# Moving evacuations to ScalarE and the normalisation and residual add to GpSimd in a pipelined attention

**Profile.** How to read it: one execution, slowest core, us unless ns; L and a number is a source line. 1 busy time by engine, 2 the same in 40 slices (tenths; PEclk the granted TensorE clock), 3 DMA queues, 4 the chain that set the end, 5 groups by cost and what they waited for, 6 DMA issues and landing times.

```text
span 234.7 us, 5963 instructions
## 1 busy us (share of the span) xinstructions
PE 205.9 (88%) x1734; PEld 106.1 (45%) x1734; DVE 194.4 (83%) x776; ACT 142.4 (61%) x255; POOL 106.4 (45%) x211
## 2 busy tenths in 40 slices
PE   0599999988858998898799999999989999999993
PEld 0567758475312232333343333433334334579663
DVE  5779979618799979999999999999999988927711
ACT  2253563615156767786778887688877796850540
POOL 3544323103757838677634364345433686403000
PEclk9999999999955569999999999999999999999999
DMA  6652200753335402633211122022200023201411
GB/s 186 162 171 101 92 0 0 268 155 116 135 137 199 142 3 71 204 120 90 67 36 50 57 68 69 2 68 68 69 2 2 1 86 101 89 3 43 139 45 45
DMA packets 21055, 20.33 MB, mean 87 GB/s; under 512 B 2086, under 2 KB 19884, under 8 KB 21036
## 3 DMA queue, kind: packets, MB, share of 16 engines
q1 hardware_dynamic: 20208, 19.57, 26.7%
q10 hardware_dynamic: 828, 0.53, 0.8%
HBM read 12.52 MB, written 7.37 MB: 85 GB/s over the span
## 4 chain that ended last, share of the span: by engine, by line
PE 62%; DVE 14%; issue 7%; POOL 6%; DMA 5%; ACT 3%; SPq 2%; ACTq 0%; DVEq 0%; POOLq 0%
PE PS L925 16%; PE PS L867 11%; PE PS L821 10%; PE PS L799 7%; PE PS L891 7%; DVE PS L1160 6%; DMA x_sb<-in_L_attn_x 2%; ACT PT L709 2%; PE PS L909 2%; DVE nmax L1160 2%; PE PS L950 2%; PE PS L787 1%; DVE xn L1068 1%; DMA k_rows<-kp 1%; PE PS L846 1%
## 5 line engine op out<-in xcount | busy, mean ns | idle before, releaser
L1160 DVE CUSTOM_DVE_ANT_0 PS<-PS,causal 128x512 f32<-128x512 f32 (+3 forms) x256 | 116.1, 527 | 11.2 <-PE PS L867 11.1
L709 ACT ACTIVATE PT<-PS 128x512 f32<-128x512 f32 x160 | 85.2, 595 | 17.1 <-PE PS L891 16.0
L594 POOL TENSOR_SCALAR_AFFINE_SELECT PT<-PT 128x512 f32<-128x512 f32 x64 | 40.3, 645 | 48.9 <-ACT PT L709 48.7
L867 PE MATMUL PS<-kb,qb 48*128 48x512 bf16 (+3 forms) x256 | 55.7, 324 | 5.7 <-DVE nmax L1160 3.4
L891 PE MATMUL PS<-qb,kb 51*128 51x128 bf16 (+3 forms) x256 | 54.1, 316 | 3.9 <-ACT PT L709 2.8
L925 PE MATMUL PS<-PT,v_st 128*32 128x256 f32 (+2 forms) x640 | 51.9, 401 | 0.0
L867 PEld LDWEIGHTS PS<-kb,qb 48*128 48x128 bf16 x256 | 18.2, 97 | 41.8 <-DVE nmax L1160 25.8
L1160 DVE DVE_READ_ACCUMULATOR2_ANT nmax<- 128x1 f32 x256 | 35.9, 140 | 0.0
L507 POOL TENSOR_TENSOR rstd<-var_eps,mhalf 128x4 f32<-128x4 f32 x12 | 12.3, 1022 | 45.9 <-DVE var_eps L1058 45.3
L821 PEld LDWEIGHTS PS<-w2e,hT 128*128 128x128 f32 x256 | 30.0, 192 | 2.0 <-issue 1.8
L821 PE MATMUL PS<-w2e,hT 128*128 128x128 f32 x256 | 30.6, 275 | 0.0
(11 more groups left out here) (92 smaller groups left out, 195.9 us busy)
## 6 DMA issues: line engine op xcount, KB each, us to landing
even_bc<-even_rows SPq DMA_DIRECT2D x8, 512.0 KB, 3.7
qb<-q_rows SPq DMA_DIRECT2D x32, 96.0 KB, 2.3
kb<-k_rows SPq DMA_DIRECT2D x32, 96.0 KB, 2.4
q_rows<-qp SPq DMA_DIRECT2D x4, 384.0 KB, 2.6
k_rows<-kp SPq DMA_DIRECT2D x4, 384.0 KB, 2.7
x_sb<-in_L_attn_x SPq DMA_DIRECT2D x4, 256.0 KB, 5.5
q_rows<-qp SPq DMA_DIRECT2D x4, 256.0 KB, 2.9
k_rows<-kp SPq DMA_DIRECT2D x4, 256.0 KB, 3.1
```

Source lines behind the costliest of these rows:

```text
L594: pool.affine_select(out=part, in_=part, compare_op=ALU.is_ge, fill=0.0, base=0, pattern=[[0, 4], [1, P]], channel_multiplier=-1).then_inc ...
L709: act.activation(PT[:, j % 2, c * 512:(c + 1) * 512], e_bank(j, c), ACT.Exp).then_inc(exp_done, 1)
L867: return pe.matmul(dst, rows_of(qb, hh, j, ROWS)[:, i * P:w], rows_of(kb, hh, j, ROWS)[:, 0:w])
L1160: return dve.tensor_tensor_reduce(out=src, in0=src, in1=causal[:, T - src.shape[1]:T], scale=-1.0, scalar=-NEG, op0=ALU.add, op1=ALU.min, ...
```

**Old kernel.**

- median of 3 runs: 235.64 us (235.1 to 235.67)
- profiled execution, its own time: 236.38 us
- its span in the trace: 234.7 us
- TensorE matmul busy: 205.9 us, 88%
- VectorE busy: 194.4 us, 83%
- ScalarE busy: 142.4 us, 61%
- GpSimd busy: 106.4 us, 45%

**Reference program.**

```python
def attn(x, w_attn, b_attn, w_proj, b_proj):
    q, k, v = jnp.split(x @ w_attn + b_attn, 3, axis=-1)      # 16 heads of 8
    q, k, v = heads(q), heads(k), heads(v)
    attn = jnp.einsum('bhqd,bhkd->bhqk', q, k) / sqrt(8)
    attn = jax.nn.softmax(jnp.where(causal, attn, -jnp.inf), axis=-1)
    y = jnp.einsum('bhqk,bhkd->bhqd', attn, v)
    return y.transpose(0, 2, 1, 3).reshape(B, T, C) @ w_proj + b_proj

x = x + 0.5 * ffn(layernorm(x))
x = x + attn(layernorm(x))        # x1 -> x2
x = x + 0.5 * ffn(layernorm(x))
```

**Change tried.** ScalarE copies the turned heads (Y, with their denominators) and the projections (PROJ) from PSUM to SBUF, in the space of two weight buffers that are no longer used. GpSimd multiplies the copied heads by the reciprocals and adds the residual stream to the copied projection, and VectorE keeps the reciprocals, read from the copy two chunks later than before. The last batch's two pairs and its projection, behind the loop, stay on VectorE. One of GpSimd's bias adds (add_bproj) moves behind the last step of batch 1, ScalarE's loop starts at batch 2 with batch 1 written out, and the statistics of the first batch behind the loop wait for that batch alone.

```diff
--- before.py
+++ after.py
@@ -130,10 +130,13 @@
         nmax_p = sb("nmax_p", [P, NT, 2, 3, 2], BF16)
         nmaxT = sb("nmaxT", [12, 2, T], BF16)
         yT_raw = sb("yT_raw", [P, T])
-        rden = sb("rden", [P, NT, 8])
+        rden = sb("rden", [P, 2, NT, 8])
         y_all = sb("y_all", [P, NT, C])
 
         yT = sb("yT", [P, T])
+
+        p_out = w1_raw[:, :, :]
+        yq_out = w2_raw[:, 0:NT * 8 * (HD + 1)].rearrange("p (i h d) -> p i h d", i=NT, h=8)
 
 
 
@@ -210,10 +213,12 @@
         y_evac = sem("y_evac")
         yq_done = sem("yq_done")
         rden_ok = sem("rden_ok")
+        yq_ok = sem("yq_ok")
         y_norm = sem("y_norm")
         yT_done = sem("yT_done")
         yT_ok = sem("yT_ok")
         proj_done = sem("proj_done")
+        p_evac = sem("p_evac")
         x2_ok = sem("x2_ok")
         stored = sem("stored")
         held = sem("held")
@@ -342,14 +347,13 @@
                 if at:
                     b2, q = at[0], 4 * at[0] + at[1]
                     if was == "Y":
-                        return [(y_norm, pair(*at) + 1)]
+                        return [(yq_ok, pair(*at) + 1)]
                     if was == "M":
                         return [(mT_ok, q + 1)]
                     if was == "YT":
                         return [(yT_ok, b2 + 1)]
                     if was == "PROJ":
-
-                        return [(s_max, S_CHUNKS * (4 * step + QUADS - 1) + before_part(QUADS - 1, was) + 1)]
+                        return [(p_evac, b2 + 1)]
                     return [(s_max, S_CHUNKS * q + int(was[1:]) + 1)]
 
         def split(eng, b, full, parts, rest, done, evac, steps):
@@ -594,15 +598,32 @@
                     pool.affine_select(out=part, in_=part, compare_op=ALU.is_ge, fill=0.0, base=0,
                                        pattern=[[0, 4], [1, P]], channel_multiplier=-1).then_inc(p_masked, 1)
 
+            def normalise(b, j):
+
+                n = pair(b, j)
+                pool.wait_ge(yq_ok, n + 1)
+                pool.wait_ge(rden_ok, n + 1)
+                dst = y_all[:, :, 8 * (j // 2) * HD:8 * (j // 2 + 1) * HD].rearrange("p i (h d) -> p i h d", d=HD)
+                pool.tensor_tensor(dst, yq_out[:, :, :, 0:HD],
+                                   view(rden[:, n % 2, :, :], [[8, NT], [1, 8], [0, HD]]), ALU.mult).then_inc(y_norm, 1)
+
+            def add_x1(b):
+
+                pool.wait_ge(p_evac, b + 1)
+                pool.wait_ge(bproj_added, b + 1)
+                pool.tensor_tensor(tiles(x2_sb, b), p_out, tiles(x1_sb, b), ALU.add).then_inc(x2_ok, 1)
+
             pool.wait_ge(v_ok, B)
             pool.wait_ge(vst_set, 3)
 
             def attention(b, steps=range(QUADS)):
                 for j in steps:
-                    for n, step in ((1, split_max), (2, stage_v), (2, mask_p)):
+                    for n, step in ((1, split_max), (2, stage_v), (4, normalise), (2, mask_p)):
                         at = back(b, j, n)
-                        if at:
+                        if at and (step is not normalise or j % 2 == 1):
                             step(*at)
+                    if j == QUADS - 1 and back(b, j, 4):
+                        add_x1(back(b, j, 4)[0])
 
 
             split_max(0, 0)
@@ -612,14 +633,19 @@
             for n, (b, j) in enumerate(((0, 2), (0, 3), (1, 0), (1, 1), (1, 2))):
                 split_max(*back(b, j, 1))
                 stage_v(*back(b, j, 2))
+                if n == 3:
+                    normalise(*back(b, j, 4))
                 for half in range(2):
                     mask_p(*back(b, j, 2), [0] if half == 0 else [1, 2, 3])
                     if n < 3:
                         part, step = next(late)
                         part(pool, B - 1, [step])
-                    else:
-                        add_bproj(2 * (n - 3) + half)
+                    elif n == 3 and half == 1:
+                        add_bproj(0)
+                    elif n == 4:
+                        add_bproj(1 + half)
             attention(1, [3])
+            add_bproj(B - 1)
             with pool.Fori(2, B) as b:
                 attention(b)
 
@@ -722,22 +748,45 @@
                 act.wait_ge(pv_done, 4 * b + j + 1)
                 act.activation(yT_raw[:, :], y_ps, ACT.Copy).then_inc(y_evac, 1)
 
+            def yq_rows(b, j):
+
+                n = pair(b, j)
+                act.wait_ge(yq_done, n + 1)
+                if j % 4 == 3:
+
+                    act.wait_ge(y_norm, n)
+                yq = ring_bank(b, j, "Y").rearrange("p (i h d) -> p i h d", i=NT, h=8)
+                act.activation(yq_out, yq[:, :, :, 0:HD + 1], ACT.Copy).then_inc(yq_ok, 1)
+
+            def proj_out(b):
+                act.wait_ge(proj_done, b + 1)
+                need(act, x2_ok, b)
+                act.activation(p_out, ring_bank(b, QUADS - 1, "PROJ").rearrange("p (i c) -> p i c", i=NT), ACT.Copy
+                               ).then_inc(p_evac, 1)
+
             def proj_rows(b):
                 act.wait_ge(yT_done, b + 1)
                 act.activation(yT[:, :], ring_bank(b, QUADS - 1, "YT"), ACT.Copy).then_inc(yT_ok, 1)
 
             def attention(b, steps=range(QUADS)):
                 for j in steps:
-                    for n, step, args in ((2, exps, (range(0, 4),)), (1, max_rows, ()), (2, exps, (range(4, 6),)),
-                                          (QUADS, proj_rows, ()), (2, exps, (range(6, 8),)), (3, y_out, ()),
+                    for n, step, args in ((2, exps, (range(0, 2),)), (QUADS, yq_rows, ()), (2, exps, (range(2, 4),)),
+                                          (1, max_rows, ()), (2, exps, (range(4, 6),)), (QUADS, proj_rows, ()),
+                                          (2, exps, (range(6, 8),)), (QUADS, proj_out, ()), (3, y_out, ()),
                                           (2, exps, (range(8, 10),))):
                         at = back(b, j, n)
-                        if step is proj_rows:
+                        if step is yq_rows:
+                            if at and j % 2 == 1 and not (isinstance(b, int) and b == B):
+                                step(*at)
+                        elif step in (proj_rows, proj_out):
                             if at and j == QUADS - 1:
                                 step(at[0])
                         elif at and not (step is y_out and at[1] % 2 == 0):
                             step(*at, *args)
-            over_batches(act, attention)
+            attention(0)
+            attention(1)
+            with act.Fori(2, B) as b:
+                attention(b)
 
 
             attention(B, [0])
@@ -1170,16 +1219,23 @@
                     last = top(1, c - 8 + 2, bank[:, 256:512])
                 last.then_inc(s_max, 1)
 
+            def denominators(b, j):
+
+                n = pair(b, j)
+                dve.wait_ge(yq_ok, n + 1)
+                dve.reciprocal(rden[:, n % 2, :, :], yq_out[:, :, :, HD]).then_inc(rden_ok, 1)
+
             def normalise(b, j):
-
 
                 n = pair(b, j)
                 dve.wait_ge(yq_done, n + 1)
+                dve.wait_ge(y_norm, n)
                 yq = ring_bank(b, j, "Y").rearrange("p (i h d) -> p i h d", i=NT, h=8)
-                dve.reciprocal(rden[:, :, :], yq[:, :, :, HD]).then_inc(rden_ok, 1)
+                dve.reciprocal(rden[:, n % 2, :, :], yq[:, :, :, HD]).then_inc(rden_ok, 1)
                 dve.wait_ge(rden_ok, n + 1)
+                yq = ring_bank(b, j, "Y").rearrange("p (i h d) -> p i h d", i=NT, h=8)
                 dst = y_all[:, :, 8 * (j // 2) * HD:8 * (j // 2 + 1) * HD].rearrange("p i (h d) -> p i h d", d=HD)
-                dve.tensor_tensor(dst, yq[:, :, :, 0:HD], view(rden[:, :, :], [[8, NT], [1, 8], [0, HD]]), ALU.mult
+                dve.tensor_tensor(dst, yq[:, :, :, 0:HD], view(rden[:, n % 2, :, :], [[8, NT], [1, 8], [0, HD]]), ALU.mult
                                   ).then_inc(y_norm, 1)
 
             def proj(b):
@@ -1192,10 +1248,8 @@
                 for j in steps:
                     here, four = back(b, j, 0), back(b, j, 4)
                     for c in range(S_CHUNKS):
-                        if four and j % 2 == 1 and c == before_part(j, "Y"):
-                            normalise(*four)
-                        if four and j == QUADS - 1 and c == before_part(j, "PROJ"):
-                            proj(four[0])
+                        if four and j % 2 == 1 and c == before_part(j, "Y") + 2:
+                            denominators(*four)
                         if here:
                             maxima(*here, c)
 
@@ -1229,8 +1283,9 @@
                 attention(b)
 
 
+            dve.wait_ge(x2_ok, 1)
+            ln_statistics(2, 0, x2_sb)
             dve.wait_ge(x2_ok, B - 1)
-            ln_statistics(2, 0, x2_sb)
             ln_statistics(2, 1, x2_sb)
             normalised(2, 0, x2_sb)
             ln_statistics(2, 2, x2_sb)
```

**After the run.** Run time went up by 3.5%.

The changed kernel takes 243.57 us (median of 4 runs, 242.66 to 245.62) against 235.65 us: a ratio of 1.0348, 95% interval 1.032 to 1.0377. It is 7.9 us slower. The profiled execution took 245.62 us, with a span of 243.9 us.

The account below looks back on a forecast made before the run. It took TensorE and VectorE as both nearly full in the attention. The terms -2.3 + 1.5 + 2.5 gave +1.7 us, cut to +1.1 us, hence 236.7 us, range 233.0 to 239.5.

Parts of the forecast that it names:

- time taken from VectorE: Attention, three batches: two multiplies and the residual add leave VectorE, 4.6 us in all, about half counted, -2.3 us.
- later turned heads: Turned output heads (YT) start about 0.5 us later behind GpSimd's multiply; +1.5 us for three batches.
- adds in front of the split: Batch ends: GpSimd's residual adds and one bias add before the maxima's split, 5.1 us, perhaps half hidden; +2.5 us.
- an earlier split: VectorE's relief lets the split of the maxima start earlier, so the sum of +1.7 us is cut to +1.1 us.
- TensorE bounds, VectorE almost: Attention: TensorE 23.57 and VectorE 24.47 of 25 us busy; VectorE time counts only where TensorE waits for it.
- 147.30 plus 0.73, 0.35 and 0.64 us: YT's start: chunk 3's maxima begin at 147.30, last 0.73, then reciprocals 0.35, multiply 0.64; given as about 148.8 us.
- the ring of PSUM banks: Batch ends: the ring and VectorE's saved time hide perhaps half of the adds' 5.1 us, so 2.5 us remain.
- ScalarE's copies are free: Attention: the copies put on ScalarE fall into its idle time and cost nothing.
- GpSimd's price: GpSimd's multiply of the heads estimated at 0.64 us, half of the 1.281 us of a 128x512 add.
- no slack: Last mask's end at 154.07 us to the maxima's transposes at 155.42 us: no slack between but the split itself.

**Why the prediction had the sign right and the size wrong.**

The main cause of the 7.9 us is the place of two adds in GpSimd's order. In every step of the attention TensorE transposes the row maxima, and GpSimd first has to split them into three bf16 terms. Right before this split, at the end of each batch, GpSimd now adds the residual stream (1.28 us), and at the first batch end also a bias (1.26 us). TensorE, whose next instruction needs the split, waited 2.29, 1.16 and 1.19 us, and around the longest of these waits its clock fell to 1.2 GHz for a while. With the bias adds alone put back to their old places the kernel took 239.54 us instead of 243.57; with the residual add also moved into GpSimd's idle time it took 236.38 us, 1.0028 times the kernel before. In ratios to the kernel before, 1.0348, 1.0152 and 1.0028, the bias add with the clock is worth some 4.6 us (4.0 us by the medians), the residual add in front of the split 2.9 us, and all the rest 0.7 us.

The terms of the prediction beside what the runs showed. The lengths are read between the transposes of the maxima in the traces, but for the clock, which is in the median:

| term | predicted, us | shown, us |
|---|---|---|
| time taken from VectorE | -2.3 | -0.6 |
| later turned heads | +1.5 | +1.1 |
| adds in front of the split | +2.5 | +4.65 |
| an earlier split | -0.6 | none seen |
| TensorE's clock | not in the sum | some +2.8 |

Point by point:

- **TensorE bounds, VectorE almost: right.** The prediction held that time taken from VectorE counts only where TensorE waits for it. Between 100 and 200 us VectorE's waits for scores were 2.2 us before and 14.0 us after; with all the work moved and no add in front of a split at a batch end they were still 6.4 us.
- **Half of VectorE's 4.6 us gained, 2.3 us: too much.** With the adds out of the way and everything moved, the kernel was still 0.28% above the kernel before. Its steps show one gain, 7.54 to 7.23 us in one step of the second batch, and the same again in the third, 0.6 us together. The later turned heads cost more than that. With the normalisation alone moved the kernel took 236.47 us; moving the residual add as well, into GpSimd's idle time, showed no gain (236.38 us).
- **The turned heads (the normalised outputs that TensorE transposes for the projection) start 0.5 us later: right in size, by luck in part.** They began 2.10 us after the transposes of the maxima instead of 1.63, and that step took 0.46 us longer; the three batch ends together 1.1 us. But the prediction's own terms, 147.30 plus 0.73, 0.35 and 0.64 us, give 149.02 us and not 148.8, 0.87 us later and not 0.5. They took over the old start of the third chunk's maxima, and these in fact begin 0.19 us behind the transposes instead of 0.78, as VectorE no longer does the old reciprocals and multiply ahead of them. The trace has TensorE idle for 1.17 us ahead of them, waiting for the multiply, but part of that idle time had been there before, spent on VectorE. A wait row is no measure of a loss; the step's length is.
- **The adds in front of the split, 5.1 us, half hidden: the step that failed most.** The prediction let the ring of PSUM banks and VectorE's saved time absorb half of them. Little was absorbed: the three waits add up to 4.64 us, and by the lengths of the steps the residual add cost 1.11, 1.15 and 1.17 us at the three batch ends and the bias add 1.22 us, 4.65 us in all. The ring gives VectorE a few banks of scores, but TensorE itself is stopped at the transposes, in its order, and it is the engine that sets the steps.
- **The clock: left out of the sum.** The granted clock was 1.00 until TensorE stood idle for those 2.29 us, fell to 0.50 in that idle time and stayed there until 138.9 us. In the profiled execution the step behind the wait took 12.14 us instead of 7.48. The other executions seem to have had less of it: their mean granted clocks were 0.950 to 0.957 against 0.937. With 4.0 us gained by putting the bias adds back, and about 1.2 us of that being the wait itself (2.29 less 1.07), the clock is worth about 2.8 us in the median, an amount worked out from the difference and not measured by itself; by the ratios it is 3.4 us. When two bias adds were moved in front of the same split in the kernel before, the wait was 2.30 us and the clock fell too, to 0.66 over 5 us, so nothing else in the change is needed for it. The Trainium skill (TensorE: Matmul & The Clock Gate, part 1) says that "the default state is throttled, and activity releases the throttle". Read so, a stall of TensorE can cost more than its own length, and the trace agrees: the clock fell to 0.50 in the idle time.
- **VectorE's relief lets the split start earlier, 0.6 us off the sum: not seen.** With all the work moved and the adds out of the way, the split began 1.31 us ahead of the transposes at the second batch end, against 1.32 us before. GpSimd's last mask, which stands in front of the split, waits for ScalarE and not for VectorE (0.98 us).
- **ScalarE's copies are free: not contradicted.** They took 0.41 and 0.60 us each, and the two kernels with copies by ScalarE and no add moved in front of a split were within 0.35% of the kernel before. What they cost by themselves was not measured apart.
- **GpSimd's price: the estimate held.** The multiply was put at 0.64 us and took 0.629. The add takes 1.27 us on GpSimd against 0.68 on VectorE. The Trainium skill (GPSIMD Engine Reference, 4.1 Engine selection) has GpSimd about twice as slow as VectorE for elementwise work of two inputs; here it is 1.9 times for the add and 1.5 times for the multiply.

The failing step could be read from the kernel before: GpSimd's last mask ended at 154.07 us and the transposes of the maxima began at 155.42 us, with nothing but the split in between. The prediction said "no slack" and then discounted the cost by half without a row that showed any. The price stood in that kernel too. One of its bias adds, 1.28 us from 113.53 us on, ran right in front of a split; TensorE waited 0.88 us for it, and that step took 8.46 us. With this add moved away the step took 7.40 us, 1.06 us less.

What stays open: what decides when the clock falls around such a wait and how long it stays down. It was about 13.7 us in one execution and about 3.4 us in another after nearly the same wait (2.29 and 2.30 us); in the first it fell 0.7 us before TensorE went on, in the second 1.0 us after. No run here tells why.

**What to carry to other kernels.**

Work moved to an engine with idle time is free only where it stands in that engine's order behind what others wait for. The share of 45% busy said nothing; the 1.28 us add cost 1.1 to 1.2 us in front of a split of the maxima wherever that was tried, at the batch ends and in other steps, and showed no cost in the idle time between two masks. When the engine that sets the pace waits for a small result of an idle one, look at what precedes that result in the order, and count added work there in full. And look at TensorE's granted clock around the wait: with 2.3 us of idle time, as here, there was a stretch at the lower clock on top.

**What the runs showed of the hardware that was not expected.**

A single idle stretch of 2.29 us of TensorE, in a stage where TensorE is otherwise busy some nine tenths of the time, came with 1.2 GHz for about 13.7 us; one of 2.30 us in another kernel with about 3.4 us; waits of 1.05 to 1.20 us, in six kernels, with none. During the long low stretch the 48x384 matmul took 0.50 instead of 0.33 us, and the step 12.14 instead of 7.48 us. The fall itself was not tied to the end of the idle time: it came 0.7 us before TensorE went on in the first case, and 1.0 us after it in the second.
